# Fewer register loads per expert tile, and the first two self-attention tiles begun in the last pair of cross-attention

**Trace summary.** One profiled execution on the slowest core, in us unless ns is written; L12 is line 12 of the kernel. 1 busy time (PEld: TensorE's weight loads), 2 busy tenths in 40 slices (PEclk: granted clock), 3 DMA queues, 4 the chain that ended last, 5 costly groups with the idle time before them and its releaser, 6 DMA issues. The chain is left out here.

```text
span 1559.2 us, 41587 instructions
## 1 busy us (share of the span) xinstructions
PE 1432.3 (92%) x15666; PEld 1194.8 (77%) x15666; DVE 877.1 (56%) x1985; ACT 782.4 (50%) x1575; POOL 520.5 (33%) x560
## 2 busy tenths in 40 slices
PE   6789999999999999999999999999997999846775
PEld 3368888888888888888888888888885766635664
DVE  7746555555655555565555556555552565556654
ACT  2245555555555565555556555555552333246332
POOL 3233333333333333333333333333330000107555
PEclk9989999999999999999999999999998999969998
DMA  6042001110111111020011101001101000147554
GB/s 241 19 150 74 29 29 35 68 29 29 74 29 29 36 67 29 29 74 29 29 38 64 29 29 74 29 29 40 47 2 58 1 18 18 49 151 209 116 118 93
DMA packets 38936, 91.22 MB, mean 59 GB/s; under 512 B 8135, under 2 KB 11722, under 8 KB 37258
## 3 DMA queue, kind: packets, MB, share of 16 engines
q1 hardware_dynamic: 31904, 72.38, 13.9%
q0 software_dynamic: 6432, 16.32, 4.5%
q10 hardware_dynamic: 434, 0.08, 0.0%
HBM read 71.93 MB, written 36.01 MB: 69 GB/s over the span
## 5 line engine op out<-in xcount | busy, mean ns | idle before, releaser
L1063 POOL TENSOR_TENSOR ksq<-kc 128x512 f32<-128x512 f32 x200 | 208.1, 1040 | 424.6 <-DVE kc L1108 422.5
L1108 DVE TENSOR_TENSOR kc<-psum,bk_sb 128x512 f32<-128x512 f32 x200 | 138.3, 691 | 240.3 <-PE psum L107 240.3
L973 ACT COPY v_sb<-psum 128x512 f32<-128x512 f32 x192 | 112.6, 586 | 281.1 <-PE psum L107 281.1
L987 ACT ACTIVATE probs<-psum 128x1024 f32<-128x1024 f32 x208 | 201.0, 1023 | 76.3 <-PE psum L1234 76.1
L1056 POOL TENSOR_TENSOR y_lo<-y_sb,y_hi 128x256 fp32r<-128x256 f32 x190 | 139.7, 735 | 234.6 <-ACT y_hi L946 234.5
L1234 PE MATMUL psum<-qbd,k 64*128 64x128 f32 x3328 | 211.9, 278 | 0.1
L1251 PEld LDWEIGHTS psum<-v_sb,probs 128*64 128x64 f32 x6144 | 186.9, 138 | 17.7 <-issue 17.5
L1114 DVE TENSOR_REDUCE kss<-ksq 128x16 f32<-128x512 f32 x200 | 136.4, 682 | 111.2 <-POOL ksq L1063 111.2
L1251 PE MATMUL psum<-v_sb,probs 128*64 128x33 f32 x6144 | 197.6, 224 | 0.0
L1234 PEld LDWEIGHTS psum<-qbd,k 64*128 64x128 f32 x3328 | 193.3, 188 | 4.5 <-ACT k L959 0.3
L107 PE MATMUL psum<-wk_hi,y_hi 128*128 128x512 f32 x400 | 177.4, 444 | 12.4 <-issue 10.3
(11 more groups left out here) (261 smaller groups left out, 2054.0 us busy)
## 6 DMA issues: line engine op xcount, KB each, us to landing
y_sb<-in_y SPq DMA_DIRECT2D x48, 512.0 KB, 3.7
slots_dram<-in_blank SPq DMA_DIRECT2D x9, 2080.0 KB
expert_raw<-in_experts SPq DMA_DIRECT2D x8, 1024.0 KB, 6.2
x_sb<-slots_dram SPq DMA_DIRECT2D x23, 260.0 KB, 2.8
x_sb<-in_x SPq DMA_DIRECT2D x1, 1536.0 KB, 10.7
wq<-in_wq SPq DMA_DIRECT2D x4, 256.0 KB, 4.9
xa_wo<-in_wo SPq DMA_DIRECT2D x1, 1024.0 KB, 12.1
y_tail<-in_y_tail SPq DMA_DIRECT2D x8, 128.0 KB, 21.4
```

Source lines behind the costliest of these rows:

```text
L987: nc.scalar.activation(probs[:, buf(u), :], psum[:, bank:bank + 2, :].rearrange("p a n -> p (a n)"), ACT.Exp, scale=SCALE).then_inc(s["ex" ...
L1063: nc.gpsimd.tensor_tensor(sq[:, buf(n)], kc[:, buf(n)], kc[:, buf(n)], ALU.mult).then_inc(s["ksq"], 1)
L1108: nc.vector.tensor_tensor(kc[:, buf(n)], psum[:, K_BANK, :], g.bk[:], ALU.add).then_inc(s["kb"], 1)
```

**Starting point.**

| | before |
|---|---|
| median of 3 runs, us | 1563.14 (1561.02 to 1565.85) |
| the profiled execution: time, us | 1561.08 |
| its span, us | 1559.2 |
| TensorE matmuls (PE), busy us | 1432.3 (92%) |
| TensorE weight loads (PEld), busy us | 1194.8 (77%) |
| VectorE (DVE), busy us | 877.1 (56%) |
| ScalarE (ACT), busy us | 782.4 (50%) |
| GpSimd (POOL), busy us | 520.5 (33%) |

**Computes.**

```python
x = x + xattn(layernorm(x), ctx_1024)   # 16 heads of 32; two softmaxes: 1585 context rows, and the last 16 rows
x = x + attn(layernorm(x))              # causal, 16 query heads, 4 key/value heads
x = x + ffn(layernorm(x))               # 8 experts, top 2 per token, silu(gate) * up, then down
# the end of xattn
ctx = ctx.transpose(0, 2, 1, 3).reshape(b, s1, QDIM)
return (ctx + ctx_dca) @ Wo + bo
# ffn
topk_scores, topk_idx = jax.lax.top_k(x @ w_gate_router.T, 2)
hidden = silu(gate) * up                # gate, up: (b, s, e, 192)
out = einsum('bsef,edf,bse->bsd', hidden, w_down_proj, weights)
```

**Patch.** In cross-attention's last pair, TensorE multiplies the first two tiles of `ctxT` by `Wo` in the last two groups, VectorE adds the product and the bias to `x`, takes the statistics and normalises, and ScalarE gives the seeds of the inverse root; the normalised rows stay in a buffer that lives on into self-attention. The last sequence's normalisation, its two transposes and its copy into `ctxT` go from the end of cross-attention into the beginning of self-attention, between the transposes of its first tile and of its second. `Wo` products of the later tiles read `ctxT` in place; the copies of its columns into `cx` fall away. In the experts block one table of expert numbers takes the place of three tables; the other two values are worked out from the number in registers, and the transposes of the next tile stand ahead of the register's load. VectorE's weight columns of tile j+1 stand behind the low half of x of tile j+1, where those of tile j stood at the head of step j. Buffers are shared or outlive a block accordingly (`kc`, `o_sb`, `rinv`, `od`, `ctx_sb`, small statistics); those lines are left out here.

```diff
@@ -1017,10 +1014,17 @@
                     k_evac(0, 1)
                     seed(0, 3)
+                def first_seed(u):
+                    act.wait_ge(s["wba"], u + 1)
+                    rsqrt_seed(nc, act, g.ln["rseed"][:, u], g.ln["rlog"][:, u], g.ln["mv"][:, u, 1:2], g.cols[:, 9:10],
+                               s["wlog"], u + 1).then_inc(s["wseed"], 1)
+
                 def steps(i, room, guarded):
                     for group in range(GR):
                         for j, u in enumerate(units(group, room)):
                             exps(i, u, j)
+                        if not room and group == GR - 1:
+                            first_seed(0)
                         if group in (1, 7):
                             ctx_evac(i * 2 + group // 6)
                         project, turned, high = (projections(group + n, room) for n in (2, 1, 3))
...
@@ -1037,9 +1041,10 @@
                                 seed(i, project[j])
                         if group in (5, 11):
                             o_evac(i * 2 + group // 6, i, GROUP[group][-1])
+                        if not room and group == GR - 1:
+                            first_seed(1)
                 batches(act, "act", first, steps)
-                ctx_evac(B)
             @block.gpsimd
             def _(pool):
...
@@ -1156,6 +1161,25 @@
                     chunks(0, projections(1, GR))
                     chunks(0, projections(2, GR))
+                def first_rows(u):
+                    dve.wait_ge(s["wop"], u + 1)
+                    x = g.x[:, u, 0:D]
+                    nc.vector.tensor_tensor(x, x, psum[:, K_BANK, :], ALU.add).then_inc(s["wx"], 1)
+                    dve.wait_ge(s["wx"], 2 * u + 1)
+                    nc.vector.tensor_tensor(x, x, g.bo[:], ALU.add).then_inc(s["wx"], 1)
+                    dve.wait_ge(s["wx"], 2 * u + 2)
+                    nc.vector.bn_stats(g.ln["st"][:, u], x).then_inc(s["wbs"], 1)
+                    dve.wait_ge(s["wbs"], u + 1)
+                    nc.vector.bn_aggr(g.ln["mv"][:, u], g.ln["st"][:, u]).then_inc(s["wba"], 1)
+
+                def first_norm(u):
+                    dve.wait_ge(s["wseed"], u + 1)
+                    rsqrt_refine(nc, dve, g.ln["rs"][:, u], g.ln["rtmp"][:, u], g.ln["mv"][:, u, 1:2], LN_EPS, g.ln["rseed"][:, u],
+                                 s["wn1"], s["wn2"], u + 1).then_inc(s["wrs"], 1)
+                    dve.wait_ge(s["wrs"], u + 1)
+                    nc.vector.tensor_scalar(kc[:, u], g.x[:, u, 0:D], g.ln["mv"][:, u, 0:1], g.ln["rs"][:, u],
+                                            ALU.subtract, ALU.mult).then_inc(s["wxn"], 1)
+
                 def steps(i, room, guarded):
                     for group in range(1, GR + 1 if room else GR):
                         if group in (5, 11) and (group == 5 or room):
...
@@ -1166,13 +1190,14 @@
                         chunks(i, projections(group + 2, room))
                         if group in (1, 2):
                             second_keys(i, group - 1)
+                        if not room and group == GR - 2:
+                            dve.wait_ge(s["km"], projected(i, PROJ - 1))
+                            first_rows(0)
+                        if not room and group == GR - 1:
+                            first_norm(0)
+                            first_rows(1)
                     if not room:
-                        dve.wait_ge(s["oe"], B + 1)
-                        nc.vector.reciprocal(rinv[:], o_sb[:, :, :, HD]).then_inc(s["rc"], 1)
-
-                        dve.wait_ge(s["rc"], B)
-                        dve.wait_ge(s["ct"], B)
-                        normalise(B - 1, dve, nc.vector)
+                        first_norm(1)
                 batches(dve, "dve", first, steps)
...
@@ -1259,6 +1284,12 @@
                     pe.wait_ge(s["ce"], b + 1)
                     transposes(pe, psum[:, TR_BANK, :], g.ctx[:].rearrange("p q d -> p (q d)"), g.ident[:],
                                2).then_inc(s["ct"], 1)
+
+                def first_product(u):
+                    for k in range(KD):
+                        last = pe.matmul(psum[:, K_BANK, :], g.ctxT[:, k // 2, k % 2, u * P + SQ:(u + 1) * P + SQ], g.wo[:, k, :],
+                                         start=(k == 0), stop=(k == KD - 1))
+                    last.then_inc(s["wop"], 1)
                 def first(guarded):
                     keys(0, 0)
...
@@ -1299,13 +1330,18 @@
                                 if j == 0 and group in (1, 7):
                                     pe.wait_ge(s["ce"], i * 2 + (group // 6 + 2))
                                 turn(i, turned[j])
+                            if not room and group == GR - 2 and j == 0:
+                                pe.wait_ge(s["kb"], projected(i, PROJ - 1))
+                                first_product(0)
+                        if not room and group == GR - 1:
+                            pe.wait_ge(s["wx"], 1)
+                            first_product(1)
                         for u in units(group, room):
                             weighted(i, u, latest)
                         for j, u in enumerate(units(group + 1, room)):
                             scores(i, u, j, guarded, projected(i, latest), projected(i, last_turned))
                 batches(pe, "pe", first, steps)
-                turn_ctx(B)
 def load_expert(sp, io, raw, e):
...
@@ -1563,13 +1598,9 @@
     r.link(dve, nc.vector.tensor_reduce(t["where"][:], t["past"][:], AX_X, ALU.add))
     nc.vector.tensor_tensor(t["first"][:], t["where"][:], r.firsts, ALU.add)
     r.link(dve, nc.vector.tensor_scalar(t["expert"][:], t["expert"][:], float(E_ - 1), None, ALU.min))
-    r.link(dve, nc.vector.tensor_scalar(t["upper"][:], t["expert"][:], float(E_ // 2), None, ALU.is_ge))
-    nc.vector.tensor_scalar(t["lower"][:], t["expert"][:], float(E_ // 2), None, ALU.is_lt)
-    r.link(dve, nc.vector.scalar_tensor_tensor(out=t["slot"][:], in0=t["upper"][:], scalar=-float(E_ // 2),
-                                               in1=t["expert"][:], op0=ALU.mult, op1=ALU.add))
-    nc.vector.tensor_scalar(t["need"][:], t["expert"][:], 1.0, None, ALU.add)
-    nc.vector.tensor_scalar(t["block"][:], t["expert"][:], float(WBLOCK), None, ALU.mult)
-    r.link(dve, nc.vector.tensor_scalar(t["at"][:], t["slot"][:], float(D), None, ALU.mult))
+    nc.vector.tensor_copy(t["index"][:], t["expert"][:])
+    nc.vector.tensor_scalar(t["upper"][:], t["expert"][:], float(E_ // 2), None, ALU.is_ge)
+    r.link(dve, nc.vector.tensor_scalar(t["lower"][:], t["expert"][:], float(E_ // 2), None, ALU.is_lt))
 def self_attention(nc, io, g, psum):
...
@@ -1710,9 +1731,6 @@
                         qv_evac(i, u)
                         if i:
                             route_evac(nc, g, act, i - 1, u, psum[:, TR, :])
-                    if more:
-                        for u in range(2):
-                            ctx_chunk(i + 1, u)
                     for u in range(2):
                         exps(i, u)
                         for n in range(2):
...
@@ -1733,8 +1751,17 @@
             @block.vector
             def _(dve):
-                for stage in ("tp", "x1", "bs", "ba", "rn1", "rn2", "rs", "xn", "ke", "sm", "mx", "sb", "ri", "co", "x2"):
+                for stage in ("ke", "sm", "mx", "sb", "ri", "co", "x2"):
                     dve.sem_inc(s[stage], 2)
+                for stage in ("tp", "x1", "bs", "ba", "rn1", "rn2", "rs", "xn"):
+                    dve.sem_inc(s[stage], 4)
+
+                nc.vector.reciprocal(g.rinv[:], g.o_sb[:, :, :, HD]).then_inc(s["last_rc"], 1)
+                dve.wait_ge(s["last_rc"], 1)
+                for n, dst in enumerate((g.ctx, g.od)):
+                    nc.vector.tensor_tensor(dst[:], g.o_sb[:, n, :, 0:HD], spread(g.rinv[:, n], HD), ALU.mult).then_inc(s["last_np"], 1)
+                dve.wait_ge(s["last_np"], 2)
+                nc.vector.tensor_tensor(g.ctx[:], g.ctx[:], g.od[:], ALU.add).then_inc(s["last_on"], 1)
                 def residual(i, u):
                     dve.wait_ge(s["op"], done(i, u))
...
@@ -1860,19 +1885,20 @@
             @block.tensor
             def _(pe):
-                for stage in ("op", "trx", "qp", "kp", "vp", "sp", "pt0", "pt1", "pv", "trc", "op2"):
+                for stage in ("trx", "qp", "kp", "vp", "sp", "pt0", "pt1", "pv", "trc", "op2"):
                     pe.sem_inc(s[stage], 2)
+                pe.sem_inc(s["op"], 4)
                 def out_product(i, u, half):
                     if half == 0:
-                        pe.wait_ge(s["cx"], done(i, u))
-
                         if u:
                             pe.wait_ge(s["tp"], done(i, 0))
                         else:
                             pe.wait_ge(s["ve"], last_one(i, 0))
                     for k in (2 * half, 2 * half + 1):
-                        last = pe.matmul(psum[:, OP, :], cx[:, u, k, :], wo[:, k, :], start=(k == 0), stop=(k == KD - 1))
```

(59 more changed lines are left out.)

**After the run.** Change in run time: -2.8%.

| | before | after |
|---|---|---|
| median, us | 1562.78 (4 runs, 1561.02 to 1565.85) | 1519.24 (4 runs, 1516.37 to 1523.18) |
| ratio, 95% interval | | 0.9722 (0.9703 to 0.9742) |
| span of the profiled execution, us | 1559.2 | 1521.3 |

The kernel became 43.5 us faster. The profiled execution of after is the slowest of its four (1523.18 us), so the two traces are only 37.9 us apart. From the page of after: the span, part 1, the granted clock of part 2, and the shares of part 4 (the chain that ended last).

What follows compares the result with a forecast made beforehand. TensorE's order was taken to bound the experts block. Savings of 20 (steady tiles) + 5 (early rounds) + 8 (seam) + 2 (copies, tables) = 35 us gave 1528 us, range 1510 to 1546.

Steps and rivals of the forecast that it cites:

- the price of a load: Experts block, TensorE: about 0.6 us for each of the next tile's three register loads; 1.4 us per tile, 20 us over 14.
- the step on the order: Experts block: transposes ahead of the one load run while VectorE makes the low half; following piece shrinks 2.34 to 0.9 us.
- the sum: Whole kernel: 20 us steady tiles, 5 us early rounds, 8 us seam, 2 us copies and tables, 35 us in all.
- The early tiles: Experts block, three rounds before the steady tiles: 1.5 us each, weight columns leaving the path, 5 us in all.
- GpSimd's limit: Experts block: GpSimd waits 1.97 us per tile for input, so it does not stop the change but leaves little beyond.
- The seam of cross-attention and self-attention: Last output copy to first query product: 20.1 us becomes 6 us, cross-attention ends about 6 us later, saving 8 us.
- The copies and the tables: Dropped copies of ctxT and the shorter expert tables: may give 2 us.
- The way to slower: Product and remainder reworked every matmul, 0.6 us per tile; Wo products delay cross-attention, seam wins nothing: 1575 us; slower 0.05.

**Why the prediction was right, and where its steps were not.**

**The main cause is the number of register loads.** TensorE takes its stream in order, and three loads per tile, each with a check of its range, stood in that stream between the hidden values' transposes and gate and up. The kernel of before with one load in place of three, and nothing else of the change, took 1531.45 us beside 1560.69 us, 29.2 us less; the changed kernel with three loads put back took 1547.92 us beside 1519.24 us, 28.7 us more. From the end of the hidden values to gate and up, a steady tile shows 2.8 to 2.9 us on average with three loads (2.46 to 3.45 us in single tiles), 1.2 us with one and 0.7 us with none: the first load shows as 0.5 us, the other two as 1.6 to 1.7 us together. In the records a load of 0.30 us takes 0.65 us of the stream with its check, so that about half of the price comes behind the load; no run left the checks out alone. The Trainium skill, "Runtime: NRT & Kernel Launch", section "Instruction fetch mechanics", puts a register load at about 200 ns. TensorE's loads from SBUF took 0.30 us in the median here, their checks not counted, and the measurement decides.

**In the steady tiles the price of a load was right, and the step on the order failed.** For tiles 8 to 22, where the time per tile is steady, the forecast put 0.6 us on each load and took 1.4 us off each of 14 tiles, 20 us in all. A load with its check measures 0.65 us, and TensorE's idle time in these tiles fell from 24.5 to 4.0 us, 20.5 us. The step that failed is that the transposes, moved ahead of the load, would run with it while VectorE makes the low half, and that part of the gain would come from there. They do run together, but with the one load put back ahead of the transposes the kernel took 1519.82 us, no more than the changed one: there the load runs beside the transposes of the hidden values. The piece from the low half to gate and up shrank to 0.57 us in the tile shown above, where 0.9 us was forecast. With one load in place of three and the old order a steady tile took 4.72 us, beside 4.68 us in the changed kernel, so that the loads alone do this.

**What the sum left out is TensorE's clock.** The 14 steady tiles gave 92.88 - 65.46 = 27.4 us and not 20. The same 333 rows of TensorE took 68.36 us before, at a mean granted clock of 0.91, and 61.44 us after, at 1.00. So part of the time stood at the lower of the two levels, 1.2 GHz, in a stretch where the engine was idle for 24.5 of 92.9 us; with 4.0 of 65.4 us idle it stayed at 2.4 GHz. That is 6.9 of the 27.4 us, and most of the 8.5 us by which the whole sum fell short (35 us forecast, 43.5 us measured). Before, the tiles came in two kinds: from one tile's gate activation to the next were 5.89 to 6.34 us in eight of 13 and 7.93 to 8.31 us in five. One of the short kind had TensorE busy for 4.29 of 5.85 us at a clock of 1.00, one of the long kind for 5.99 of 8.00 us at 0.79. With three loads put back the clock was 0.94 and the rows took 66.04 us. The Trainium skill, "TensorE: Matmul & The Clock Gate", section "Part 1: The HAM clock gate", says that activity releases the throttle; the trace agrees, with these numbers.

**The early tiles came out near their size, but the traces do not say why.** Forecast 5 us from the weight columns and the loads; tiles 0 to 8 took 54.75 us and then 48.80 us, 5.95 us. They took 51.37 us with one load alone, 49.26 us with only the load put back ahead of the transposes and 49.73 us with only the weight columns put back. But the experts block of before took 57.42 us there behind the changed cross- and self-attention, so that traces of one block lie 2.7 us apart, and differences of this size settle nothing. The medians say more on the two edits together, the order of load and transposes and the place of the weight columns. One load alone (29.2 us) and the changed cross- and self-attention alone (8.7 us) leave 5.6 us of 43.5 us for them, if the parts add up. With three loads in both kernels, the one with the two edits took 1547.92 us, 6.35 us less than the one without them (1554.27 us), though their intervals still touch; by the traces 3.8 us of it lie in tiles 8 to 22. Put back one at a time, each cost 0.6 us, within the intervals. So the two together seem to be worth some 6 us, and either one most of it. No run has one load and the changed cross- and self-attention without these two edits, and how the 6 us divide and where they arise stays open.

**GpSimd's limit was named rightly, from one of its shorter waits.** The forecast said that GpSimd's 1.97 us of waiting per tile would not stop the change but leave little beyond it. In 13 steady tiles of before these waits were 1.73 to 4.17 us, 2.7 us on average, so that there was more room than the one row shows, and the tiles gave 1.95 us each. The scatters now follow one another in 4.47 to 5.36 us; in two of the three steps above 5 us GpSimd waits for an earlier scatter to land, in the third for ScalarE. With no load at all the chain ran on GpSimd alone and the kernel took 1512.64 us, some 5 to 7 us less than the changed one.

**The seam of cross-attention and self-attention came out near its forecast.** Forecast: cross-attention 6 us longer, 6 us left between the last output copy and the first query product in place of 20.1 us, a gain of 8 us. The trace: 5.5 us longer, 6.84 us left (1192.23 to 1199.07), 7.70 us gained. The stretch from the last groups to the first query product measured the same 24.42 us in all six traces with the new seam, and with the seam alone the kernel took 1554.27 us, 8.7 us less.

**The copies and the tables gave less than 2 us.** The forecast had 2 us for them. The shorter tables gave 0.64 us, and the copies that fell away nothing that the traces show: self-attention became shorter by what its first query product did, 1.67 us in one trace and 0.67 us in another. That is the clock: the product took 6.22 us at a granted clock of 0.58 before, 5.55 us at 0.66 in the changed kernel and 4.55 us at 0.81 with the seam alone.

**The way to slower did not come.** It had the product and remainder of the expert number worked out again at every matmul. The 12 matmuls of gate and up take 0.18 us apiece at full clock in both traces (2.19 us in all), 276 register instructions of 0.05 us stand at the expert products in both, and the page counts 161 instructions fewer (41587 to 41426).

**What to carry to other kernels.**

An "issue" gap of a TensorE stream that repeats per tile is worth counting in register loads: load one value and work the others out in registers before moving anything around. Ask for the records of the line that loads: here they give the price before any change is made, and show that about half of it comes with the range check. With one load left, putting it back ahead of the transposes cost nothing here that the medians show. Add the engine's pace to the sum: idle time that goes can bring the clock back as well, here a quarter of the steady tiles' gain, and look at what becomes the next limit, here GpSimd's scatters and their landing.

**What was not expected of the hardware.**

Three register loads from SBUF cost TensorE's stream about 2 us per tile: 0.30 us each and as much again for the check of the range, and one of the three often took longer, up to 1.00 us. One load with the register arithmetic behind it showed as 0.5 us. Stretches with idle time of 1.6 to 1.8 us per tile (22.5 and 24.5 us over 14 tiles) had a mean granted clock of 0.94 and 0.91. The first 1170 us of the program, with identical instructions, ended up to 8.4 us apart in six profiles; the cause of that stays open.
